# A fused attention and mixture-of-experts kernel: where the high parts of the expert weights lie, and how many of them there are

## What was changed

The high part of each tile of w13 and w2 becomes one piece of 16 KB per partition, so each product with it is one matmul of 512 columns. Room for the pieces comes from buffers of the attention and routing stages, laid beside each other: tile 0 of w13 and tile 0 of w2 follow each other in a longer split_ops, tile 2 of w13 takes xT_sb with xn_even, and tile 1 of w2 takes a new buffer that first holds the transposed rows and the small routing arrays. The second tile of w2 is now split as well, from block 17 on; with both split, one copy and one subtraction of 256 columns make the parts of g. VectorE's two halves of a w2 tile's low part now stand on either side of turn_g, and TensorE waits for them ahead of the last products instead of ahead of all. The scratch for dynamic DMA goes from 4096 to 2048 bytes.

```diff
-PEELED = 14
 SPLIT_FROM = (4, 6, 7, 11)
 WARMING = 9
-W2_SPLIT_FROM = PEELED - 1
-assert KN == NB == 4 and T == 4 and KF == 2 and COLS == P and BLOCKS % GATHERS == 3 and (BLOCKS - 1 - PEELED) % GATHERS == 0
+W2_FROM = (13, 17)
+assert KN == NB == 4 and T == 4 and KF == 2 and COLS == P and BLOCKS % GATHERS == 3
...
+        w2_hi1 = sb("w2_hi1", [P, E * N])
+        turned, w2_hi1b = parts(w2_hi1, E * N // 2, E * N // 2)
+        routing = iter(range(0, 768, 32))
...
+        lower, iota_f, wg_sb = route(E, E), route(P), route(KN, E)
+        g_hi, g_lo = sb("g_hi", [P, 2 * P], F32R), sb("g_lo", [P, 2 * P], F32R)
+        ones, before = g_hi[:, 0:P], g_hi[:, P:2 * P]
...
-        split_ops = sb("split_ops", [P, 2 * KN * N + 2 * KN * L], F32R)
-        probsT_hi, probsT_lo, xT_hi, xT_lo = (
-            v.rearrange("p (k n) -> p k n", k=KN) for v in parts(split_ops, KN * N, KN * N, KN * L, KN * L))
-
-        xgT_hi, xgT_lo, w13_hi0_f1, w13_hi1 = parts(split_ops, 2 * KN * P, 2 * KN * P, E * F, 2 * E * F)
+        split_ops = sb("split_ops", [P, 2 * KN * N + 2 * KN * L + 2 * TOPK * T * P], F32R)
+        *attend_ops, hots = parts(split_ops, KN * N, KN * N, KN * L, KN * L, 2 * TOPK * T * P)
+        probsT_hi, probsT_lo, xT_hi, xT_lo = (v.rearrange("p (k n) -> p k n", k=KN) for v in attend_ops)
+
+        xgT_hi, xgT_lo, w13_hi0, w2_hi0 = parts(split_ops, 2 * KN * P, 2 * KN * P, E * 2 * F, E * N)
         xgT_hi, xgT_lo = (v.rearrange("p (u k m) -> p u k m", u=2, k=KN) for v in (xgT_hi, xgT_lo))
 
-        xT_sb = sb("xT_sb", [P, KN, L])
-        w13_hi0_f3 = xT_sb[:].rearrange("p k l -> p (k l)").bitcast(F32R)
+        xT_xn = sb("xT_xn", [P, KN * L + T * N])
+        xT_sb, xn_even = parts(xT_xn, KN * L, T * N)
+        xT_sb = xT_sb.rearrange("p (k l) -> p k l", k=KN)
...
-        w13_hi2 = sb("w13_hi2", [P, E * 2 * F], F32R)
+        w13_hi1 = sb("w13_hi1", [P, E * 2 * F], F32R)
         probsT_hi, probsT_lo = ([even, odd.rearrange("p (k n) -> p k n", k=KN)] for even, odd in (
-            (probsT_hi, w13_hi2[:, 0:KN * N]), (probsT_lo, w13_hi2[:, KN * N:])))
+            (probsT_hi, w13_hi1[:, 0:KN * N]), (probsT_lo, w13_hi1[:, KN * N:])))
         rows_hi = rows_sb[:].bitcast(F32R)
 
-        w13_hi = [[(slice(0, F), w13_hi0_f1), (slice(F, 2 * F), w13_hi0_f3)], [(slice(0, 2 * F), w13_hi1)],
-                  [(slice(0, 2 * F), w13_hi2[:])], [(slice(0, 2 * F), rows_hi)]]
+        w13_hi = [w13_hi0, w13_hi1[:], xT_xn[:].bitcast(F32R), rows_hi]
         w13_lo = [w[:].bitcast(F32R) for w in w13_raw]
 
-        gT_hi, gT_lo = ones[:], before[:]
-
-        w2_hi = [hots[:], turned[:].bitcast(F32R)]
-        w2_lo = w2_raw[0][:].bitcast(F32R)
+        gT_hi, gT_lo = g_hi[:, 0:P], g_lo[:, 0:P]
+
+        w2_hi = [w2_hi0, w2_hi1[:].bitcast(F32R)]
+        w2_lo = [w[:].bitcast(F32R) for w in w2_raw]
...
+        def experts_half(raw, high, h):
+
+            columns = slice(h * (E // 2) * 2 * F, (h + 1) * (E // 2) * 2 * F)
+            return raw[:, columns], high[:, columns]
...
             def turn_g(j):
 
                 dve.wait_ge(gt_done, j + 1)
-                if isinstance(j, int) and j < W2_SPLIT_FROM:
+                if j < W2_FROM[0]:
                     nc.vector.tensor_copy(glT, ps_gt).then_inc(glT_ready, 1)
-                else:
+                elif j < W2_FROM[1]:
                     nc.vector.tensor_copy(gT_hi, ps_gt[:, 0, :]).then_inc(gT_hi_ready, 1)
                     nc.vector.tensor_copy(glT[:, 1, :], ps_gt[:, 1, :])
-                    dve.wait_ge(gT_hi_ready, j - W2_SPLIT_FROM + 1)
+                    dve.wait_ge(gT_hi_ready, j - W2_FROM[0] + 1)
                     nc.vector.tensor_tensor(gT_lo, ps_gt[:, 0, :], gT_hi,
                                             ALU.subtract).then_inc(glT_ready, 1)
-
-            def w2_low(h):
-
-                dve.wait_ge(w2_raw_read, 1)
-                dve.wait_ge(w2_hi_ready, h + 1)
-                whole, high = w2_half(h)
-                nc.vector.tensor_tensor(whole.bitcast(F32R), whole, high, ALU.subtract)
+                else:
+                    both = ps_gt.rearrange("p k m -> p (k m)")
+                    nc.vector.tensor_copy(g_hi[:], both).then_inc(gT_hi_ready, 1)
+                    dve.wait_ge(gT_hi_ready, j - W2_FROM[0] + 1)
+                    nc.vector.tensor_tensor(g_lo[:], both, g_hi[:], ALU.subtract).then_inc(glT_ready, 1)
+
+            def w2_low(k, h):
+
+                dve.wait_ge(w2_raw_read, k + 1)
+                dve.wait_ge(w2_hi_ready, 2 * k + h + 1)
+                whole, high = experts_half(w2_raw[k], w2_hi[k], h)
+                nc.vector.tensor_tensor(whole.bitcast(F32R), whole, high, ALU.subtract).then_inc(w2_lo_ready, 1)
...
-                if s == PEELED:
-                    for h in range(2):
-                        w2_low(h)
                 e = expert_of(s)
+                halved = [k for k in range(KF) if s == W2_FROM[k] + 1]
+                for k in halved:
+                    w2_low(k, 0)
                 if s > 0:
                     turn_g(s - 1)
+                for k in halved:
+                    w2_low(k, 1)
...
-                if k == 0:
+                if k < 2:
+                    act.wait_ge(av_done, T * NB)
+                elif k == 2:
                     act.wait_ge(xT_lo_ready, T * NB)
-                elif k == 1 or k == 2:
-                    act.wait_ge(av_done, T * NB)
-                elif k == 3:
+                    for i in range(2):
+                        act.wait_ge(xn_stored[NB - 2][i], 16)
+                        act.wait_ge(xn_stored[NB - 4][i], 16)
+                    act.wait_ge(xnt_done, T * (NB - 1))
+                else:
                     for i in range(2):
                         act.wait_ge(x2_stored[i], 16 * NB)
                         act.wait_ge(xn_stored[NB - 1][i], 16)
                         act.wait_ge(xn_stored[NB - 3][i], 16)
                     act.wait_ge(xnt_done, T * NB)
-                whole, high = w13_half(k, h)
+                whole, high = experts_half(w13_raw[k], w13_hi[k], h)
...
-            def w2_high(h):
+            def w2_high(k, h):
 
                 act.wait_ge(table_done, NB)
                 act.wait_ge(w2_loaded, 16 * 4)
-                whole, high = w2_half(h)
+                if k == 1:
+                    act.wait_ge(slots_ready, len(PARTS))
+                    act.wait_ge(last_weights_stored, 16 * 2)
+                whole, high = experts_half(w2_raw[k], w2_hi[k], h)
                 nc.scalar.copy(high, whole).then_inc(w2_hi_ready, 1)
...
-                    if s == W2_SPLIT_FROM - 3 + h:
-                        w2_high(h)
+                    for k in range(KF):
+                        if s == W2_FROM[k] - 3 + h:
+                            w2_high(k, h)
...
-                all_columns = slice(0, 2 * F)
-                passes = [(xgT, k, [(all_columns, w13_raw[k])]) for k in range(n_split, KN)]
+                passes = [(xgT, k, w13_raw[k]) for k in range(n_split, KN)]
                 passes += [(xgT_hi, k, w13_hi[k]) for k in reversed(range(n_split))]
                 passes += [(xgT_lo, k, w13_hi[k]) for k in range(n_split)]
-                passes += [(xgT_hi, k, [(all_columns, w13_lo[k])]) for k in range(n_split)]
-                for n, (rows, k, weights) in enumerate(passes):
+                passes += [(xgT_hi, k, w13_lo[k]) for k in range(n_split)]
+                for n, (rows, k, w) in enumerate(passes):
                     if n == KN:
                         pe.wait_ge(xgT_lo_ready, j + 1 - SPLIT_FROM[0])
                     if n == len(passes) - 1 and k < n_split and SPLIT_FROM[k] == j:
                         pe.wait_ge(w13_lo_ready, 2 * (k + 1))
-                    for columns, w in weights:
-                        width = columns.stop - columns.start
-                        mm = nc.tensor.matmul(ps_e[par][:, columns], rows[:, par, k, :], w[:, bass.ds(e * width, width)],
-                                              start=(n == 0), stop=(n == len(passes) - 1))
+                    mm = nc.tensor.matmul(ps_e[par][:], rows[:, par, k, :], w[:, bass.ds(e * 2 * F, 2 * F)],
+                                          start=(n == 0), stop=(n == len(passes) - 1))
                     if isinstance(j, int) and n == 0 and n_split < KN and SPLIT_FROM[n_split] == j + 1:
...
-                if isinstance(j, int) and j < W2_SPLIT_FROM:
-                    for k in range(KF):
-                        mm = nc.tensor.matmul(ps_a[par][:], glT[:, k, :], w2_raw[k][:, bass.ds(e * N, N)],
-                                              start=(k == 0), stop=(k == KF - 1))
-                        if k == 0 and j == W2_SPLIT_FROM - 1:
-                            mm.then_inc(w2_raw_read, 1)
+                plain = [k for k in reversed(range(KF)) if j < W2_FROM[k]]
+                split = [k for k in range(KF) if j >= W2_FROM[k]]
+                merged = len(split) == KF
+                if merged:
```

(96 more changed lines are left out.)

## The program it belongs to

```python
x = x + tanh(g_xattn) * attention(layernorm(x), ctx_1024)      # (4, 512, 512)
t = layernorm(x).reshape(2048, 512)
routing_weights = sigmoid(t @ Wg.T)                            # 8 experts, the best 2 of each token
h1 = einsum('th,efh->tef', t, W1); h3 = einsum('th,efh->tef', t, W3)
g = silu(h1) * h3 * expert_w[:, :, None]                       # F = 256
out = einsum('tef,ehf->th', g, W2)                             # back to 512 columns
x = x + tanh(g_ffn) * out
```

## Baseline

| | before |
|---|---|
| median of 3 runs | 346.31 us (344.5 to 346.74) |
| the profiled execution | 345.52 us |
| its span in the trace | 343.7 us |
| mean granted TensorE clock | 0.968 of full |
| TensorE busy | 327.5 us (95% of the span) |
| VectorE busy | 192.4 us (56%) |
| ScalarE busy | 148.2 us (43%) |
| GpSimd busy | 167.6 us (49%) |
| TensorE's share of the chain that ended last | 78% |

### One profiled run, no edit

One profiled execution on the slowest core, in us unless ns is written; L12 is line 12 of the kernel. 1 busy time (PEld: TensorE's weight loads), 2 busy tenths in 40 slices (PEclk: granted clock), 3 DMA queues, 4 the chain that ended last, 5 costly groups with the idle time before them and its releaser, 6 DMA issues.

```text
span 343.7 us, 5435 instructions
## 1 busy us (share of the span) xinstructions
PE 327.5 (95%) x1579; PEld 239.6 (70%) x1579; DVE 192.4 (56%) x475; ACT 148.2 (43%) x262; POOL 167.6 (49%) x176
## 2 busy tenths in 40 slices
PE   8999999998999899999999998999999999999992
PEld 5458668757887845576767676787778778778761
DVE  2496468985998428847986738334334433432430
ACT  2648474535544344747635642223332322323320
POOL 2735714713494602551865763644553664454323
PEclk9999998996799879999999999999999999999999
DMA  7969799196913491663157376455656655654544
GB/s 198 390 228 433 248 334 416 52 302 212 416 72 105 103 326 62 151 105 59 36 117 127 63 131 118 75 112 89 124 100 122 100 96 115 114 95 103 92 62 61
DMA packets 22300, 53.82 MB, mean 157 GB/s; under 512 B 3872, under 2 KB 3904, under 8 KB 21248
## 3 DMA queue, kind: packets, MB, share of 16 engines
q0 software_dynamic: 8800, 20.64, 33.4%
q1 hardware_dynamic: 13472, 32.83, 26.6%
HBM read 33.74 MB, written 19.73 MB: 156 GB/s over the span
## 4 chain that ended last, share of the span: by engine, by line
PE 78%; DVE 12%; issue 3%; ACT 2%; DMA 2%; POOL 1%; POOLq 1%; DVEq 0%; SPq 0%; ACTq 0%
PE ps_e L1431 33%; PE ps_a L1458 7%; PE ps_a L1453 6%; PE ps_t L1326 5%; PE ps_a L1316 4%; PE ps_a L1461 4%; PE ps_r L1266 3%; PE ps_e L1316 3%; PE ps_e L1441 3%; PE ps_e L1244 3%; PE ps_e L1233 2%; PE ps_a L1463 2%; DVE split_ops L485 1%; DVE st L522 1%; DMA plain_ops<-ctx_cols 1%
## 5 line engine op out<-in xcount | busy, mean ns | idle before, releaser
L1174 POOL DMA_INDIRECT out<-plain_ops,slot_tok x39 | 65.7, 1685 | 78.6 <-ACT plain_ops L1019 38.5
L753 DVE SCALAR_TENSOR_TENSOR plain_ops<-plain_ops,probs_xg,ps_e 128x256 f32<-128x256 f32 x39 | 18.7, 480 | 85.0 <-ACT plain_ops L1013 83.2
L1158 POOL DMA_INDIRECT probs_xg<-xn_dram,slot_tok x39 | 45.3, 1161 | 21.1 <-issue 13.1
L1013 ACT ACTIVATE plain_ops<-ps_e 128x256 f32<-128x256 f32 x39 | 15.0, 384 | 81.9 <-PE ps_e L1431 81.9
L1019 ACT COPY plain_ops<-ps_a 128x512 f32<-128x512 f32 x39 | 22.9, 587 | 42.4 <-PE ps_a L1463 28.4
L1431 PE MATMUL ps_e<-split_ops 128*128 x136 | 38.6, 344 | 0.0
L1431 PE MATMUL ps_e<-w,split_ops 128*128 x128 | 35.7, 397 | 0.0
L1458 PE MATMUL ps_a<-w,plain_ops 128*128 x52 | 26.8, 596 | 2.1 <-DVE before L765 2.1
L1431 PEld LDWEIGHTS ps_e<-split_ops 128*128 128x128 f32 x136 | 25.6, 188 | 4.6 <-issue 1.9
L1431 PEld LDWEIGHTS ps_e<-w,split_ops 128*128 128x128 f32 x128 | 24.1, 188 | 5.7
L1431 PE MATMUL ps_e<-w,turned 128*128 x56 | 28.0, 633 | 0.0
(11 more groups left out here) (204 smaller groups left out, 661.7 us busy)
## 6 DMA issues: line engine op xcount, KB each, us to landing
w<-w SPq DMA_DIRECT2D x4, 2048.0 KB, 12.2
xT_sb<-x_cols SPq DMA_DIRECT2D x4, 1024.0 KB, 6.5
w<-w SPq DMA_DIRECT2D x4, 1024.0 KB, 7.9
w<-x_rows SPq DMA_DIRECT2D x4, 512.0 KB, 8.1
rows_sb<-x_rows SPq DMA_DIRECT2D x4, 512.0 KB, 8.8
out<-w SPq DMA_DIRECT2D x4, 512.0 KB, 5.4
xn_dram<-xn_even SPq DMA_DIRECT2D x4, 512.0 KB, 4.4
out<-rows_sb SPq DMA_DIRECT2D x4, 512.0 KB, 6.8
```

What stands on the lines that cost most here:

```text
L1158: nc.gpsimd.indirect_dma_start(xg[:, buf, :], None, xn_dram[0:rows, :], bass.IndirectOffsetOnAxis(ap=slot_tok[:, j:j + 1], axis=0)).then_i ...
L1174: nc.gpsimd.indirect_dma_start(out[0:rows, :], bass.IndirectOffsetOnAxis(ap=slot_tok[:, j:j + 1], axis=0), y_sb[:, par, :], None, compute_ ...
```

## A guess before measuring

The prediction took TensorE to set the pace from block 14 on. Merging (-0.4 us), the second tile's split (-3.5) and the change-overs (-0.3) summed to -4.2 us, so 342.1 us, range 340.3 to 345.0 us.

## On the chip

Change in run time: -0.85%.

| | before | after |
|---|---|---|
| median of 20 runs of each | 346.06 us | 343.81 us |
| the profiled execution | 345.52 us | 343.09 us |
| its span in the trace | 343.7 us | 341.1 us |
| TensorE busy, matmuls | 327.5 us, 1579 | 323.4 us, 1479 |
| VectorE busy | 192.4 us | 200.4 us |

The ratio of after to before is 0.9915, 95% interval 0.9893 to 0.9937: about 2.9 us less (0.0085 x 346). It leaves out eight of the 20 runs after (345.26 to 346.22 us), which count as slow because they are over 1.5% above the fastest, 339.82 us. Between the medians of all 20 the difference is 2.25 us, and between the two traced executions 2.6 us.

A forecast was written before the change was run, and what follows sets the result against it.

The forecast's parts named there:

- within 1%: Whole kernel: a time within 1% of the kernel before, chance 0.33; faster by over 1% had 0.62, slower 0.05.
- milder miss: Blocks 14 and 18: the stalls there eat another 2 us, and the kernel ends at 344 us.
- TensorE bounds the blocks: From block 14 on: the chain of waits goes through TensorE's matmuls alone, so the time of its passes counts.
- A split of the second tile saves 0.16 us a block: Projection, blocks 17 to 38: three passes take 0.70 us instead of 0.86 plain; 3.5 us over 22 blocks.
- Merging the 256-column pieces is worth almost nothing: High-part matmuls: two passes of 256 columns come as fast as one of 512; 0.01 us a block, 0.4 in all.
- The change-over of w2 costs 0.3 us less in all: Blocks 14 and 18: idle time of 1.27 us becomes 0.4 at block 14 and 0.6 at block 18.
- The halved scratch for dynamic DMA as the way to a slower kernel: From block 16: if indirect transfers waited for each other, a block takes about 9.4 us, the kernel about 447 us.

## Looking back

### Why the kernel gained 2.3 to 2.9 us and not 4.2

The main cause of the gain is the split of w2's second tile; more than half of what it brings is spent at the change-over in block 18, where VectorE makes the tile's low part. The kernel went from 346.06 to 343.81 us (ratio 0.9915, 0.9893 to 0.9937); the traced executions lie 2.6 us apart. Read in the traces, without the subtractions of the second tile, but with its split passes, TensorE went from the hidden layer of block 1 to that of block 38 in 197.94 us; with the second tile never split it took 201.13 us. So the split passes bring 3.19 us there. The two subtractions cost 1.91 us of it (199.85 in the changed kernel against 197.94), and 1.28 us are left. The other 1.43 us of the 2.71 gained on this stretch were there with the second tile unsplit: 0.50 us at block 14 and 0.93 us spread over the blocks.

The forecast was 4.2 us: 3.5 from the split, 0.4 from wider matmuls, 0.3 from the change-overs. The measured time lies in its range, in the class "within 1%" that had a chance of 0.33; 0.62 had been given to a gain of over 1%. The forecast had also named what came about as a milder miss: stalls at blocks 14 and 18 that eat another 2 us and end at 344 us.

**TensorE bounds the blocks: right, but for the change-overs.** From block 15 on the chain of waits runs through TensorE's matmuls from block to block, before and after, and the cheaper projection showed in the spacing of the blocks at once. In blocks 14 and 18 of the changed kernel it runs through VectorE's two subtractions.

**A split of the second tile saves 0.16 us a block: right for the single block, a little high in the sum.** The forecast took it from the chain: 0.86 us plain against three passes of 0.233 us. Between blocks 19 and 37 the kernel with the tile plain took 89.90 us, the one with it split 86.87 us: 0.168 us in each of 18 blocks. The last stretch, from block 37 to 38, gained nothing (5.06 us against 5.04 with the tile plain); TensorE stood idle 0.23 us ahead of the last hidden layer, for a cause that is open. The forecast counted 22 projections; the stretch up to block 38 holds 20 of them and gained 3.19 us of the 3.5. The Trainium skill (FP8 and Floating Point Precision, TensorE Precision Notes) says that true FP32 takes four passes through the array. The trace does not count the passes, but its times fit that: 0.86 us is four times 0.215 us, and it was replaced by three passes. Those came 0.233 us apart and not 0.215, so the saving is less than a quarter of 0.86 us.

**Merging the 256-column pieces is worth almost nothing: right in kind, too small in size.** The forecast had 0.4 us in all. With the same data but two of 256 columns again, the stretch from block 1 to 38 was 0.57 us longer, 0.022 us a late block. Leaving out the two change-overs, which vary by themselves, it is 0.69 us. There the kernel with the second tile unsplit gained 0.87 us over the one before, so wider matmuls explain most of that gain, and some 0.2 us were not isolated.

**The change-over of w2 costs 0.3 us less in all: this is the step that failed.** It was forecast as 0.9 us saved at block 14 and 0.6 us lost at block 18. Measured were 0.50 us saved (11.74 to 11.24 us from block 13 to 15) and 1.90 us lost (9.82 us from block 17 to 19 without the subtractions, 11.72 with them). Two things were missed:

- *VectorE had more work at the change-over than a block lasts, and TensorE lost time in three places.* At block 18 it does subtraction (2.29 us), turn_g (0.84), subtraction (2.28), gated product (0.47) and the low part of the next rows (0.68), in that order: 6.56 us, where a late block lasts 4.83. The forecast set only the wait ahead of the low passes (0.98 us in the trace) against TensorE. Beside the kernel without these subtractions, the first high pass starts 3.45 us after the hidden layer instead of 3.23, as turn_g is late; the first low pass starts 1.37 us after the last high one instead of 0.24; and from there to the next hidden layer it takes 1.12 us instead of 0.59. That is 0.22, 1.13 and 0.53 us, 1.88 of the 1.90. At block 14 the wait itself was as forecast, 0.44 us for 0.4, but there too the time behind it was longer. Why TensorE needs longer behind the wait is not isolated. The gated product, which the transposes of g need and which stands behind the second subtraction, is not shown to be the reason: it ended at 233.73 us (233.26 + 0.47) and the transposes began at 234.40. In TensorE's own order a load of the expert's number into a register stands at that place; no run moved it.
- *The register load had moved into the path.* In the changed kernel VectorE loads the expert's number before the first subtraction, where it had stood behind. The trace has VectorE idle for 0.36 and 0.40 us there. With the load put back behind the first subtraction the two change-overs took 0.31 and 0.49 us less. The diff shows this line's move, and the forecast read past it.

Together these steps are worth 1.7 us: 1.4 us lost at the change-overs where 0.3 us less was forecast. The larger gain of the merging gave 0.2 to 0.5 us of that back, and the split fell 0.3 us short up to block 38. What follows the start of the last hidden layer took 0.3 us more (14.34 us against 14.03) instead of less. Two split projections save 0.3 us in it. But the last turn_g, with two operations of 0.42 us in place of three of 0.28 us, lets TensorE start 1.04 us after VectorE begins instead of 0.82 us, and behind TensorE's last matmul it took 6.97 us instead of 6.61. That last part lay between 6.6 and 7.1 us in the five changed kernels, so how much of it the change made is open. In the traces the sum is 4.2 - 1.7 + 0.5 - 0.3 - 0.3, and 0.2 us by which block 1 began earlier: the 2.6 us measured there.

**The halved scratch for dynamic DMA as the way to a slower kernel: it did not come about.** The forecast gave it as a case that nothing in the profile spoke for: a block of 9.4 us, from a scatter and a gather of 4.7 us each (a gather took 4.2 us in that trace). The scatters landed in a median of 4.7 us before and after, GpSimd spent a median of 1.59 us on each in both, and with the scratch halved but the subtractions left out the stretch around block 18 was the shortest of all. The scratch itself was not put back in a run, so a small effect is not ruled out.

### What to carry to other kernels

A split that saves TensorE a fixed time a block has a one-time price: the conversion of the weights by an engine that also stands in the loop. Add up that engine's work in the block of the change-over and compare it with how long a block lasts, then work out its whole order, and ask for each operation behind the conversion who waits for it; here 1.9 of 3.2 us went that way. And compare the positions of register loads in a diff as carefully as those of arithmetic: one that was hidden can land in front of the operation that the bottleneck waits for.

### What the runs showed of the hardware that was not expected

- VectorE stood idle 0.36 to 0.40 us ("issue") before an operation that follows a load of a register from memory, and not when the operation was put ahead of the load.
- After the wait at block 18 TensorE's first matmuls took longer in the chain than in an unbroken stream: two low passes 0.75 us instead of 0.46, then 0.19 us of idle time, then two transposes 0.43 us instead of 0.22. Here the stall cost more than its idle time. In the kernel before, whose wait of 1.27 us at block 14 stood ahead of the whole projection, only the first two matmuls took longer (1.10 us instead of 0.86), and the transposes took their usual 0.22.
- Two fp32r matmuls of 256 columns in place of one of 512 cost about 0.006 us, although each loads its weights anew: 0.022 us for the four such pairs of a block.
